# Two gated cross-attention layers with expert FFNs: two half-batch streams become four per-batch streams, and the first half's FFN runs before the second half's

**Trace summary.** One profiled execution on the slowest core, in us unless ns is written; L12 is line 12 of the kernel. 1 busy time (PEld: TensorE's weight loads), 2 busy tenths in 40 slices (PEclk: granted clock), 3 DMA queues, 4 the chain that ended last, 5 costly groups with the idle time before them and its releaser, 6 DMA issues.

```text
span 249.7 us, 3260 instructions
## 1 busy us (share of the span) xinstructions
PE 220.2 (88%) x988; PEld 163.3 (65%) x988; DVE 169.2 (68%) x427; ACT 142.9 (57%) x267; POOL 75.9 (30%) x94
## 2 busy tenths in 40 slices
PE   0699899989998995899947849999999999999993
PEld 0476765665576553888525736778888888888881
DVE  3714577577667799569994753955695676749594
ACT  2547366554646663008633557667677777777750
POOL 2564502100210038108844110043635333352000
PEclk9999999999999999559997976999999999999999
DMA  6675000000000000200003000004424415020102
GB/s 184 169 121 158 4 0 0 0 3 0 0 0 0 0 0 1 88 0 0 0 0 84 3 3 0 0 5 168 140 72 127 110 58 161 7 87 22 62 0 84
DMA packets 14146, 11.98 MB, mean 48 GB/s; under 512 B 1526, under 2 KB 12078, under 8 KB 14134
## 3 DMA queue, kind: packets, MB, share of 16 engines
q1 hardware_dynamic: 14134, 11.84, 16.9%
HBM read 11.28 MB, written 0.56 MB: 47 GB/s over the span
## 4 chain that ended last, share of the span: by engine, by line
PE 71%; DVE 17%; issue 3%; ACT 3%; POOL 3%; DMA 2%; SPq 0%; DVEq 0%; POOLq 0%
PE PS L1443 18%; PE PS L1428 17%; DVE xn_tok L707 4%; PE PS L1079 3%; PE PS L1150 3%; PE PS L1111 2%; PE PS L1182 2%; PE PS L1178 2%; PE PS L1141 2%; DMA c_tok<-in_ctx 2%; PE PS L1166 2%; PE PS L1172 2%; PE PS L1190 2%; PE PS L1185 2%; DVE st L682 2%
## 5 line engine op out<-in xcount | busy, mean ns | idle before, releaser
L1041 DVE TENSOR_TENSOR hl<-PS,hh 128x1024 fp32r<-128x1024 f32 x32 | 39.1, 1223 | 27.0 <-ACT PS L663 26.6
L662 ACT ACTIVATE hh<-PS,b1s 128x1024 fp32r<-128x1024 f32 x32 | 35.7, 1116 | 23.3 <-PE PS L1428 21.9
L663 ACT ACTIVATE PS<-PS,b1s 128x1024 f32<-128x1024 f32 x32 | 34.4, 1076 | 0.0
L383 POOL TENSOR_TENSOR rst<-mse,neg_half 128x4 f32<-128x4 f32 x7 | 8.1, 1161 | 61.5 <-DVE mse L749 61.5
L1443 PE MATMUL PS<-hh,w2l 128*128 128x512 f32 x64 | 20.1, 395 | 0.0
L1443 PE MATMUL PS<-hl,w2h 128*128 128x512 f32 x64 | 20.1, 395 | 0.0
L1443 PE MATMUL PS<-hh,w2h 128*128 128x512 f32 x64 | 20.1, 395 | 0.0
L423 POOL TENSOR_TENSOR w1h<-w1r,ones 128x512 fp32r<-128x512 f32 x8 | 8.3, 1044 | 35.8 <-ACT PS L663 35.8
L1428 PE MATMUL PS<-xh,w1h 128*128 128x512 f32 x60 | 18.9, 395 | 0.0
L1428 PE MATMUL PS<-xl,w1h 128*128 128x512 f32 x60 | 18.6, 392 | 0.0
L1428 PE MATMUL PS<-xh,w1l 128*128 128x512 f32 x60 | 18.5, 389 | 0.0
(11 more groups left out here) (232 smaller groups left out, 505.2 us busy)
## 6 DMA issues: line engine op xcount, KB each, us to landing
w1r<-in_L_ffn_W SPq DMA_DIRECT2D x8, 256.0 KB, 4.2
w2r<-in_L_ffn_W SPq DMA_DIRECT2D x8, 256.0 KB, 4.8
tr<-gates_dram SPq DMA_DIRECT2D x4, 512.0 KB, 4.0
tz<-gates_dram SPq DMA_DIRECT2D x4, 512.0 KB, 4.6
x_tok<-in_x SPq DMA_DIRECT2D x2, 256.0 KB, 3.3
c_tok<-in_ctx SPq DMA_DIRECT2D x1, 512.0 KB, 5.2
we<-in_L_ffn_We SPq DMA_DIRECT2D x1, 512.0 KB, 4.3
wo<-in_L_xattn_Wo SPq DMA_DIRECT2D x1, 512.0 KB, 7.4
```

The source lines that it names most:

```text
L383: pool.tensor_tensor(rst[:, tiles(h)], mse[:, tiles(h)], neg_half[:, 0:HT], ALU.pow).then_inc(rst_ready, 1)
L662: act.activation(hh[u % NH][:, :], hid, ACT.Gelu, bias=b1s[s][:, c:c + 1]).then_inc(hh_ready, 1)
L663: act.activation(hid, hid, ACT.Gelu, bias=b1s[s][:, c:c + 1]).then_inc(gelu_ready, 1)
L1041: dve.tensor_tensor(hl[u % NH][:, :], PS[:, 2 * (u % 2):2 * (u % 2) + 2, :].rearrange("p a b -> p (a b)"), hh[u % NH][:, :].bitcast(f32), ...
```

**Timings so far.**

- Median of 3 runs: 252.74 us (251.26 to 253.76)
- Span of the profiled execution: 249.7 us
- TensorE matmuls busy: 220.2 us (88%), 988 instructions
- VectorE busy: 169.2 us (68%), 427
- ScalarE busy: 142.9 us (57%), 267
- GpSimd busy: 75.9 us (30%), 94
- Chain that ended last: TensorE 71%, VectorE 17%, issue 3%, ScalarE 3%, GpSimd 3%, DMA 2%

**Task.**

```python
# layer 0 attention (slots): three trips, each with a softmax over the slots and a GRU cell
Pn = rmsnorm(P, input_norm_w); k_proj = Pn @ Wk.T; v_proj = Pn @ Wv.T
for _ in range(3):
    sn = rmsnorm(slots, slot_norm_w); q_proj = sn @ Wq.T
    scores = einsum('bkd,bmd->bkm', q_proj, k_proj) * SCALE
    attn = softmax(scores, axis=-2)
    attn = attn / (sum(attn, axis=-1, keepdims=True) + EPS)
    slots = gru_cell(einsum('bkm,bmd->bkd', attn, v_proj), slots, ...)
# layer 0 FFN: 8 experts of one 128x128 matrix, the best 2 by logits, softmax of these two
# layer 1 attention: q, k, v of width 64, softmax, out = tile(ctx, 16) @ Wo + bo
# layer 1 FFN: 8 experts, 128 -> 512 -> 128, top 2 of the router
h = gelu(einsum('td,edh->eth', xf, W1) + b1, approximate=False)
expert_out = einsum('eth,ehd->etd', h, W2) + b2
out = einsum('etd,te->td', expert_out, weights)

x = x + tanh(g_xattn[0]) * attention0(_layernorm(x), ctx)
x = x + tanh(g_ffn[0])   * ffn0(_layernorm(x))
x = x + tanh(g_xattn[1]) * attention1(_layernorm(x), ctx)
x = x + tanh(g_ffn[1])   * ffn1(_layernorm(x))
```

**Modification.** Each of the four batches is now a stream of 256 tokens with two PSUM banks of its own and one counter per engine; the loops are gone, and every engine executes one written-out order in which steps of the streams alternate. Streams 0 and 1 are the first half, 2 and 3 the second. In the slot trips the scores are taken from the slots without their norm; VectorE multiplies the row of norms in afterwards, in the instruction that takes the maximum (`scale_scores`), for which ScalarE copies the norms out of PSUM. In the layer 1 attention the key and query matrices are folded into one in advance, and the query's bias rides in a row of ones. All split weights of the last FFN stay in SBUF, and GpSimd splits them during the slot trips. The last FFN has 64 units of three up and three down matmuls of 512 columns: 32 units for the first half, then 32 for the second. The unrounded Gelu goes to SBUF (`hx`), and GpSimd adds the gated outputs. The order of TensorE shows how the streams are laid among each other; the other engines follow it. Cut, with the functions of the last FFN and the new ones of the trips:

```diff
-        SC = PS[:, 0:4, :].rearrange("p (h b) c -> p h b c", h=2)
-        R_, Z_, XN_, HN_ = 4, 5, 6, 7
...
-            def slot_norm(n, h):
-                dve.wait_ge(rb_ps, n)
-                dve.tensor_tensor(sn[:, cols(h)], SC[:, h, 1, :], slots[:, cols(h)], ALU.mult).then_inc(sn_ready, 1)
...
-            def up(i, u):
-
-                s, c = (u // NC) % 2, u % NC
                 k = slice(c * P, (c + 1) * P)
                 if c == 0:
-                    pe.wait_ge(w1_ready, 2 * i + u // NC + 1)
-                pe.wait_ge(hl_ready, 2 * NC * i + u - 1)
-                for w, x, start, stop in ((w1h, xh, True, False), (w1h, xl, False, False), (w1l, xh, False, True)):
-                    for h in range(2):
-                        last = pe.matmul(PS[:, 2 * (u % 2) + h, :], w[s][:, k], x[:, cols(h)], start=start, stop=stop)
-                last.then_inc(w1_ps, 1)
...
-            with pe.Fori(1, NE // 2 - 1) as i:
-                expert_pair(i, False)
-            expert_pair(NE // 2 - 1, True)
...
+        w1h = sb("w1h", [P, NE, HID], f32r)
+        w1l = sb("w1l", [P, NE, HID], f32r)
+        w2h = sb("w2h", [P, NE, NC, D], f32r)
+        w2l = sb("w2l", [P, NE, NC, D], f32r)
...
+        hx = [c_tok[:, s * HT:(s + 1) * HT, :].rearrange("p t d -> p (t d)") for s in range(2)]
+        NG = 4
+        wbc = sb("wbc", [P, NG, HW])
...
+        def SC(s):
+            return PS[:, 2 * s, :]
+
+        def GB(s):
+            return PS[:, 2 * s + 1, :]
...
+        def up_bank(n):
+            return PS[:, 4 * (n // UNITS) + n % 2, :]
+
+        def down_bank(k):
+            return PS[:, 4 * (k // NE) + 2 + k % 2, :]
...
+            def split_up(e):
+                pool.wait_ge(ld_w1[e % 2], 16 * (e // 2 + 1))
+                pool.tensor_copy(w1h[:, e, :], w1r[e % 2][:, :]).then_inc(up_high, 1)
+                pool.wait_ge(up_high, e + 1)
+                pool.tensor_tensor(w1l[:, e, :], w1r[e % 2][:, :], w1h[:, e, :].bitcast(f32),
+                                   ALU.subtract).then_inc(up_split, 1)
...
+            def add_output(k):
+                h, e = k // NE, k % NE
+                pool.wait_ge(y1_gated, k + 1)
+                if e >= 2:
+                    pool.wait_ge(y1_added, (NE - 2) * h + e - 1)
+                pool.tensor_tensor(acc[:, half_cols(h)], acc[:, half_cols(h)], yg[k % 2], ALU.add).then_inc(y1_added, 1)
...
+            first_rstd(0); context_rstd(0); first_rstd(1); context_rstd(1); fold_wo(); we0_high(); we0_low()
+            slot_rstd(0, 2); split_up(0); slot_rstd(1, 2); split_down(0); split_up(1); split_down(1); split_up(2)
+            split_down(2); split_up(3); slot_rstd(0, 3); slot_rstd(1, 3); split_down(3); split_up(4); split_down(4)
+            split_up(5); split_down(5); split_up(6); norm_rstd(0, 1); split_down(6); slot_rstd(2, 2); norm_rstd(1, 1)
+            slot_rstd(3, 2); split_up(7); split_down(7); sum_experts(0, 0); sum_experts(1, 0); sum_experts(0, 1)
+            sum_experts(1, 1); norm_rstd(0, 2); norm_rstd(1, 2); norm_rstd(0, 3); slot_rstd(2, 3); norm_rstd(1, 3)
...
+            def rstd_rows(s, i):
+                act.wait_ge(pe_done[s], PE_AT["rstd_rows", i])
+                act.activation(rst_rows[:, cols(s)], GB(s)[:, 0:S], ACT.Copy).then_inc(act_done[s], 1)
...
+            def gelu(n):
+                e, c = n // NC % NE, n % NC
+                b = vec[:, R_B1 + NC * e + c:R_B1 + NC * e + c + 1]
+                act.wait_ge(w1_ps, n + 1)
+                if n >= NH:
+                    act.wait_ge(h_used, n - NH + 1)
+                act.activation(hh[n % NH][:, :], up_bank(n), ACT.Gelu, bias=b)
+                if n >= 2:
+                    act.wait_ge(hl_ready, n - 1)
+                act.activation(hx[n % 2], up_bank(n), ACT.Gelu, bias=b).then_inc(gelu_ready, 1)
...
+            def scale_scores(s, i):
+
+                if i == 1:
+                    dve.wait_ge(crs_ready, s // 2 + 1)
+                dve.wait_ge(pe_done[s], PE_AT["scores", i])
+                dve.wait_ge(act_done[s], ACT_AT["rows", i])
+                for m in range(MT):
+                    t = MT * s + m
+                    last = dve.tensor_tensor_reduce(E[:, t, :], SC(s)[:, m * S:(m + 1) * S], rst_rows[:, cols(s)],
+                                                    crs[:, t:t + 1], LOWEST, ALU.mult, ALU.max, row_max[:, t:t + 1])
+                last.then_inc(dve_done[s], 1)
+                dve.wait_ge(dve_done[s], DVE_AT["scaled", i])
+                dve.tensor_scalar_mul(neg_max[:, tiles(s)], row_max[:, tiles(s)], -1.0).then_inc(dve_done[s], 1)
...
+            def gelu_low(n):
+                dve.wait_ge(gelu_ready, n + 1)
+                dve.tensor_tensor(hl[n % NH][:, :], hx[n % 2], hh[n % NH][:, :].bitcast(f32), ALU.subtract).then_inc(hl_ready, 1)
...
+            def gate_output(k):
+                h, e = k // NE, k % NE
+                dve.wait_ge(h_used, NC * (k + 1))
+                dve.wait_ge(ld_gates[k % NG], 16 * (k // NG + 1))
+                if h == 1 and e == 1:
+                    dve.wait_ge(oT_ps[0], 2)
+                elif h == 1 and e == 2:
+                    dve.wait_ge(y1_added, NE - 2)
+                elif e >= 3:
+                    dve.wait_ge(y1_added, (NE - 2) * h + e - 2)
+                dst = acc[:, half_cols(h)] if e == 0 else yg[k % 2]
+                dve.scalar_tensor_tensor(dst, down_bank(k), vec[:, R_B2 + e:R_B2 + e + 1], wbc[:, k % NG, :],
                                          ALU.add, ALU.mult).then_inc(y1_gated, 1)
+
...
+            def up(n):
+                h, e, c = n // UNITS, n // NC % NE, n % NC
+                if c == 0:
+                    pe.wait_ge(up_split, e + 1)
+                if n % UNITS == 0:
+                    normed(h)
+                if n % UNITS >= 2:
+                    pe.wait_ge(gelu_ready, n - 1)
                 k = slice(c * P, (c + 1) * P)
+                exact_product(up_bank(n), (w1h[:, e, k], w1l[:, e, k]),
+                              (xh[:, half_cols(h)], xl[:, half_cols(h)])).then_inc(w1_ps, 1)
+            def down(n):
+                h, e, c = n // UNITS, n // NC % NE, n % NC
+                k = NE * h + e
+                pe.wait_ge(hl_ready, n + 1)
                 if c == 0:
+                    pe.wait_ge(down_split, e + 1)
+                    if e == 1:
+                        pe.wait_ge(gT_ready[h], 1)
+                    if e >= 2:
+                        pe.wait_ge(y1_gated, k - 1)
                 for w, x, start, stop in ((w2h, hh, c == 0, False), (w2h, hl, False, False), (w2l, hh, False, c == NC - 1)):
+                    last = pe.matmul(down_bank(k), w[:, e, c, :], x[n % NH][:, :], start=start, stop=stop)
                 last.then_inc(h_used, 1)
 
+            def sum_tokens(h):
...
+            context_columns(0); slot_query_keys(); vec_a_(); first_columns(0); slot_keys(0); first_columns(1)
+            gru_transposes(); hidden(0, 1); rstd_rows(0, 1); hidden(1, 1); scores(0, 1); rstd_rows(1, 1); scores(1, 1)
+            state_gates(0, 1); value_gates(); state_gates(1, 1); updates(0, 1); updates(1, 1); attn_transposes()
+            update_columns(0, 1); context_columns(1); update_columns(1, 1); update_gates(0, 1); candidate(0, 1)
+            update_gates(1, 1); candidate(1, 1); vectors(); slot_keys(1); first_columns(2); hidden(0, 2)
+            mean_squares(0, 2); attn_key_weights(); hidden(2, 1); hidden(1, 2); mean_squares(1, 2); rstd_rows(0, 2)
+            scores(0, 2); state_gates(0, 2); rstd_rows(2, 1); first_columns(3); scores(2, 1); rstd_rows(1, 2)
+            scores(1, 2); updates(0, 2); state_gates(1, 2); hidden(3, 1); update_columns(0, 2); rstd_rows(3, 1)
+            state_gates(2, 1); updates(1, 2); update_gates(0, 2); candidate(0, 2); update_columns(1, 2); scores(3, 1)
+            update_gates(1, 2); candidate(1, 2); updates(2, 1); state_gates(3, 1); hidden(0, 3); mean_squares(0, 3)
+            update_columns(2, 1); hidden(1, 3); mean_squares(1, 3); updates(3, 1); update_gates(2, 1); rstd_rows(0, 3)
+            scores(0, 3); rstd_rows(1, 3); scores(1, 3); state_gates(0, 3); state_gates(1, 3); updates(0, 3)
+            update_columns(3, 1); updates(1, 3); update_columns(0, 3); candidate(2, 1); update_gates(3, 1)
+            update_gates(0, 3); candidate(0, 3); update_columns(1, 3); candidate(3, 1); hidden(2, 2)
+            update_gates(1, 3); candidate(1, 3); mean_squares(2, 2); slot_tokens(0); attn_keys(0); folded_values()
+            attn_values(0); slot_tokens(1); attn_keys(1); hidden(3, 2); attn_values(1); norm_columns(0, 1)
+            mean_squares(3, 2); rstd_rows(2, 2); route_logits(0); experts(0, 0, 0); norm_columns(1, 1); scores(2, 2)
+            experts(0, 0, 1); route_logits(1); experts(1, 0, 0); rstd_rows(3, 2); scores(3, 2); experts(1, 0, 1)
+            experts(0, 1, 0); experts(0, 1, 1); state_gates(2, 2); updates(2, 2); state_gates(3, 2); experts(1, 1, 0)
```

(179 more changed lines are left out.)

1743 lines of the change are left out of this document (731 added, 1012 removed).

**Estimate beforehand.** TensorE was taken to bound the trips and last FFN, with a 62 us gap between to fill. Slots to 61 us, FFN from 98, 159 after the mixed stretch, plus 14, 44 and 5: 222, with misalignment 225 us, range 209 to 242.

**Effect.** Run time went up by 8.8%.

The changed kernel takes 273.69 us (median, 272.64 to 274.71), against 252.69 us for the kernel before beside it: a ratio of 1.0876, 95% interval 1.081 to 1.0941. Now and then an execution of either kernel is slower than the others; the ratios here are taken without those, and are not the quotients of the medians (which would be 1.083 here). Its profiled execution spans 271.1 us, that of before 249.7 us.

A forecast was written before the change was run, and what follows sets the result against it.

The forecast's parts named there:

- the second half's work fits into what the first leaves free: 87.5 to 150 us: second half's trips lie in the first half's 62 us gap, its own gap in the first's FFN.
- Two streams with right of way take 16 us a trip and leave the slots at 61 us: Slot trips: held less by TensorE than by their own dependences, 16 us a trip against 21; 13 + 48 = 61 us.
- Half of the tiles cross to the FFN in 36 us: From slots to last FFN: half the tiles cross the gap in about 36 us, FFN starts at about 98 us.
- the sum of 222 us: Whole kernel: 159 us, then 14 of lone attention, 44 of units and 5 of tail, before a few for imperfect alignment.
- The mixed stretch takes 61 us, the lone attention 14: From 98 to 159 us: 44 us of units plus 17 on TensorE; then last attention alone between units 31 and 32.
- The last 32 units take 44 us and the tail 5: Kernel's end: the second half's FFN units at the undisturbed rate, 44 us, then 5 us of tail.
- ScalarE keeps pace with TensorE: In an FFN unit: two Gelus about 1.2 us against six matmuls 1.37 us, so the FFN keeps its undisturbed rate.
- The strongest way to the other side: Last FFN: units take 1.9 us, not 1.37, fixed orders stall; 34 us more, about 257 us; slower by over 1%: 0.08.

**Why the prediction was wrong.**

The forecast was 225 us, faster; the kernel takes 273.69 us against 252.69, slower by 8.8%.

**The main cause.** The forecast took it that the second half's work fits into what the first half leaves free. It does not: two half-batches laid over one another in separate steps cost more than two half-batches that share each stage, and no order of the steps tried wins it back. With the second half left out, the first half needs 113.1 us to its last FFN. The kernel before brings both halves there at 150.2 us, 37.1 us later. In the changed kernel the second half holds the first up by 13.7 us (126.7 against 113.1), and from the first unit to the second half's first (unit 32) pass 88.1 us, of which the 32 units alone account for 46.6: together 55.2 us for the second half, 18.1 more. These 46.6 us, the second half's units and the tail come to 102.88 us; in the kernel before it is 99.54 us from the last FFN to the end, 3.3 less. These two make the 21.4 us between the profiled executions. This sum says where the time goes, not why; and what one half takes alone in the kernel before was not measured. That it isn't the right of way is shown by orders: the second half's steps beside earlier units took 272.56 us, the second half ahead of the first half's units 269.67 us, no right of way for anybody 270.95 us, all within 4.1 us of the changed kernel and 6.9% or more above the kernel before. The cost only moves: without any right of way the first unit starts at 155.2 us, 5 us later than before the change, and the rest takes 112.5 us against 99.5.

**What in the separate steps costs it.** One part is measured. GpSimd's splits of the weights, moved into the trips, slow VectorE's instructions there: a multiply of two elements a partition, 0.17 us by itself, took up to 1.06 us beside them and ended with GpSimd's subtraction. (Its longest, 2.0 us, stood beside the fold of `Wo`, which the kernel before does in its first trip too.) With seven of eight experts' loads and splits left out the kernel took 266.65 us, 7 us less. So the splits in the trips make a third of the 21, at most: the kernel before may pay something for its own splits beside the experts, which no run tells. For the rest the traces show the places, but no run isolates it: in the trips a VectorE instruction over 256 columns takes 0.42 us where one over 512 took 0.69, so two narrow ones cost 0.84; the scores need a copy by ScalarE and the small multiply, though a product of 0.69 us over the half's slots is gone for it; VectorE is busy 193.0 us against 169.2 and fills 93% to 95% of the time from 75 to 115 us. How much of the remaining 14 us is VectorE's time and how much is waiting in fixed orders stays open.

**"Two streams with right of way take 16 us a trip and leave the slots at 61 us": half right.** Alone and with one expert's splits left, the second and third trips took 16.1 and 16.7 us. But the first ended at 35.4 us where the sum had 29, the splits added 4.5 us over the trips (72.6 against 68.1 us), and the second half's steps another 6.5: the slots ended at 79.1 us. I had read both halves' 21 us trips as limited by TensorE and taken it that the second half's work would fit into what the first leaves free, for nothing.

**"Half of the tiles cross to the FFN in 36 us": too short.** Both halves had crossed in 60.4 us (89.8 to 150.2). Alone half of them took 40.5 us (72.6 to 113.1), with the second half's trip between their steps 47.6 us (79.1 to 126.7). Half the tiles cost two thirds of the time: as an estimate from these two, twice 40.5 less 60.4, some 20 us do not fall with the tiles. A part of this can be TensorE's clock, which was granted at 0.68 in the lone half's crossing (73 to 113 us) and 0.84 in that of before (88 to 150 us); no run separates the two. With the slots this puts the first unit at 126.7 us, not 98, and makes 28.7 of the 49.1 us that the sum of 222 us was short of the profiled 271.1; this is the largest step.

**"The mixed stretch takes 61 us, the lone attention 14": 64.4 and 23.7 us.** The mixed stretch, from the first unit to the last of the first half's matmuls before the pause (126.71 to 191.16), came out near its 61. The units there are slower only where the second half's steps stand among them, 1.5 to 5.7 us each; units 7 to 17 stand alone and take 1.39 us. The pause until unit 32 is what was mis-sized. The second half was not as far as the sum had it: after the last of these matmuls VectorE still had its expert sums and norms to do, 5.1 us, before the attention began. The attention itself then took 17.3 us for half the tiles (196.2 to 213.6), as much as for all of them before (132.9 to 150.2); its first products ran at the lower clock, 0.53 of full speed, with TensorE nearly idle ahead of them (four took 2.05 us there, eight 1.89 us for the first half). When the second half's steps were laid beside earlier units, the pause went, but TensorE waited 5.05 us in front of one of its transposes, with a ready unit behind it, and unit 32 came no earlier (215.3 against 214.8 us).

**"The last 32 units take 44 us and the tail 5": 48.7 and 7.6 us.** Undisturbed units do run at 1.39 us, so that rate was right; what is longer are the first units of the half, among its routing and gates, which now come once for each half, with the clock granted at 0.65 from 213.6 to 218 us; and the tail. That ScalarE keeps pace with TensorE was right as well: the two Gelus of a unit take 690 and 683 ns but overlap, 1.27 us from the start of the first to the end of the second, in a unit of 1.39.

**The strongest way to the other side** was named as units that no longer overlap, at 1.9 us each for all 64. It is not what happened: units alone ran at 1.39 us, only the mixed ones were slow. The second part of that sentence, stalls of fixed orders in the mixed stretch, is part of it. Its 257 us lies nearer to the measured time, but not for its main reason.

**What to carry to other kernels.**

- A stage in which all engines wait in turn looks like room for other work, but splitting the tiles to fill it makes the same chain run twice. First measure what half the tiles take by themselves: here three quarters of the time of all (113.1 of 150.2 us). The second half cost 37.1 us on top of that where the two share their stages; laid over the first half's work it cost 55.2.
- Count the overlap on every engine that the two parts share, and in instructions as well as columns. Where steps stand in one fixed order, a ready step waits for whatever stands ahead of it (5.05 us here), so free time on an engine is not room by itself.
- Before background work is moved under a stage, ask whether it touches the engine on that stage's chain: GpSimd was nearly idle in the trips, and using it there cost 7 us.

**What the runs showed of the hardware.**

- VectorE's slowdown beside GpSimd falls on instructions whose inputs lie in SBUF, and not on the one that reads PSUM: of twelve products of the same size each, those from SBUF took 426 to 1,495 ns, those from PSUM 424 to 425 ns, six of them beside a GpSimd instruction. A slowed multiply of two elements a partition ended within 0.04 us of GpSimd's instruction, seven times of seven, however long that had still to run.
- ScalarE changes its function table when it goes between Exp and Gelu; the changed kernel has four loads more (6 against 2). ScalarE's timeline there:

```profile
131.01 0.68 ACT L625 ACTIVATE c_tok<-PS,vec 128x512 f32<-128x512 f32 x1
131.70 1.28 ACT L545 ACT_TABLE_LOAD   x1
133.00 0.51 ACT L545 ACTIVATE E<-E,neg_max 128x256 f32<-128x256 f32 x1
```

The switch takes 1.31 us from the end of one instruction to the start of the next (131.69 to 133.00). By the Trainium skill, page "ScalarE: Activation LUTs", section "What ACT_TABLE_LOAD costs", a switch takes about 2.66 us with its drain; this trace shows no such drain, and the measurement decides.
